# Attention taken by pairs of images and half of the heads, with the weighing in four crossed fp32 tiles

### Which function is being tuned?

```python
h = tok(x, W, b)                       # patches (32, 49, 768) @ W.T + b -> (32, 49, 256)
# attention on layernorm(h): 32 half-heads of 8 for q and k, 16 heads of 16 for v
att = einsum('bhtd,bhsd->bhts', q * hd**-0.5, k) / sqrt(hd)
att = softmax(where(causal, att, -inf))
att = att.reshape(B, 16, 2, T, T)
att = att[:, :, 0] - lambda_full * att[:, :, 1]
out = einsum('bhts,bhsd->bhtd', att, v)
out = out * rsqrt(mean(out * out, -1) + eps) * gamma * (1 - LAMBDA_INIT)
h = h + out @ w_proj
# h + top-2 of 16 experts (hidden 128) + sigmoid-gated shared expert (hidden 512), on layernorm(h)
```

### What does the change do?

A pair of slots no longer takes one image with all heads but the two images of a tile with half of the heads. The scores keep their count and shapes. The weighing becomes, for each pair of slots, 32 fp32 products of 49 rows by 17 columns (49 or 64 wide in the output's partitions) in the four crossed tiles of the array, where 8 products of 113 rows by 128 columns stood; they read the values where the first stage keeps them (`vst`, now 17 wide with a column of ones), so `vx`, its memsets and its two ScalarE copies per image are gone. Lambda is applied by GpSimd to the reciprocals, once per tile. The weighed sums are kept once per tile (one ScalarE copy of 113x544 in place of four of 64 or 49x272), and the reciprocal, the scaling and the difference are also taken once per tile. The weighing comes once for each pair of slots, two slots after the last one's exponentials, from four `PT` buffers. The later steps of a tile get new lags (the top-2 choice 18 slots after the tile's first slot, where it was 15, so the slot list ends at 87, where it ended at 84), new places in the engines' slot lists, and the projection writes bank 6 in place of bank 7.

```diff
-VW = 34
-VN = 64
+VW = 17
+VT = 2 * HP * VW
@@ lags
-        LAST = 84
+        QK, PART0, REST, PART1, PART2 = 2, 2, 3, 4, 5
+        RAW, RZ, NORM, MS, LOG, HEAD = 6, 6, 7, 8, 9, 9
+        AO, AOH, AOL, PROJ, H2 = 12, 12, 12, 13, 13
+        ROOT2, HN2, HN2T, H2T, LOW, GATE, LOGIT, TOP = 14, 14, 15, 15, 16, 16, 16, 18
+        TOPPED = 4 * (NT - 1) + TOP
+        LAST = TOPPED + 9
@@ GpSimd
+            def normalise(t):
+                pool.wait_ge(rz_done, t + 1)
...
+                G.tensor_tensor(wz[:].rearrange("p a m j -> p (a m) j"), rz[:].rearrange("p a m j -> p (a m) j"),
+                                bc(one_neglam[:].unsqueeze(1), [128, 2 * HP, 2]), ALU.mult).then_inc(weight_made, 1)
...
+                G.tensor_tensor(on[:].rearrange("p a m d -> p (a m) d"), raw[:].rearrange("p a m n -> p (a m) n")[:, :, 0:16],
+                                bc(wz[:].rearrange("p a m j -> p (a m j)").unsqueeze(2), [128, 4 * HP, 16]), ALU.mult).then_inc(on_done, 1)
@@ ScalarE
-            def vx_block(i):
...
-                for j in range(2):
-                    A.activation(vx[i % NVX][SLOT * j:SLOT * j + S, j, 0:HP * VW].rearrange("p (h t n) -> p h t n", h=HP, t=2)[:, :, :, 0:16],
-                                 vst[r:r + S, i // 2, :].rearrange("p (h t n) -> p h t n", h=HP, t=2), ACT.Copy,
-                                 scale=neglam[r:r + S, 0:1] if j else 1.0).then_inc(vx_made, 1)
-            def keep_weighed(i):
...
-                for jj in range(2):
-                    r = slice(SLOT * jj, SLOT if jj == 0 else JT)
-                    A.activation(raw[b][r], both_halves[r, :, :, 17 * jj:17 * jj + 17], ACT.Copy).then_inc(raw_kept, 1)
+            def keep_weighed(t):
+                act.wait_ge(weighed, 2 * t + 2)
+                need(act, on_done, t)
+                act.wait_ge(pool_init, 12)
+                A.activation(raw[0:JT].rearrange("p a m n -> p a (m n)"), pair[0:JT, :, 0:VT], ACT.Copy).then_inc(raw_kept, 1)
@@ TensorE, scores
                 for m in range(8):
+                    tok = slice((2 * n + m % 2) * S, (2 * n + m % 2 + 1) * S)
                     for b in range(2):
                         for jj in range(2):
-                            q = 8 * b + m
+                            q = 8 * b + 4 * v + m // 2
@@ TensorE, weighing
-            def weigh(u):
-                b, i = u % 2, u // 2
-                pe.wait_ge(exped, u + 1)
-                pe.wait_ge(vx_made, 2 * i + 2)
-                need(pe, raw_kept, 2 * i)
-                for m in range(4):
-                    h0 = (4 * b + m) * VW
-                    last = T.matmul(bank[4 + b][0:JT, m * 2 * VN:(m + 1) * 2 * VN].rearrange("p (j n) -> p j n", j=2), PT[b][:, m, 0:JT],
-                                    vx[i % NVX][:, :, h0:h0 + VN], start=True, stop=True)
-                last.then_inc(weighed, 1)
+            def weigh_pair(p):
+                t, v = divmod(p, 2)
+                pe.wait_ge(exped, 2 * p + 2)
+                pe.wait_ge(pads_set, 1)
+                if v == 0:
+                    need(pe, raw_kept, t)
+                for b in range(2):
+                    for m in range(4):
+                        q = 8 * b + 4 * v + m
+                        for x in range(2):
+                            for a in range(2):
+                                c = a ^ x
+                                row = slice(SLOT * a, SLOT * a + S)
+                                to = slice(SLOT * c, SLOT if c == 0 else JT)
+                                h0 = (q // 2 * 2 + c) * VW
+                                last = T.matmul(pair[to, a, q * VW:(q + 1) * VW], PT[(2 * p + b) % 4][row, m, to],
+                                                vst[row, t, h0:h0 + VW], start=True, stop=True)
+                last.then_inc(weighed, 1)
             def slot(u):
...
-                if 0 <= u - 2 < HALVES:
-                    weigh(u - 2)
+                if u % 2 == 0 and 0 <= u // 2 - 2 < IMAGES:
+                    weigh_pair(u // 2 - 2)
```

More of the change, by code:

```diff
@@ L28 @@
 IC = JT + 1
-NVX = 3
 PARTS = 6
@@ L199, in build @@
         bias = ea("bias", [TT, D])
-        vst = ea("vst", [128, NT, D])
-        vx = [ea(f"vx{n}", [JT, 2, HP * VW + VN - VW]) for n in range(NVX)]
+        vst = ea("vst", [128, NT, VT])
         sel_bf = ea("sel_bf", [128, 128], BF16)
@@ L216, in build @@
         Sm = [ea(f"Sm{n}", [128, 4, 2, SLOT]) for n in range(2)]
-        PT = [ea(f"PT{n}", [JT, 4, IC]) for n in range(2)]
-        on = ea("on", [128, 2, 8, 16])
+        PT = [ea(f"PT{n}", [JT, 4, IC]) for n in range(4)]
+        on = ea("on", [128, 2, 2 * HP, 16])
         att = [ea(f"att{n}", [128, 2, HP, 16]) for n in range(2)]
@@ L223, in build @@
         aT_l = ea("aT_l", [128, 2, 2, S], F32R)
-        raw = [ea(f"raw{n}", [128, 2, 8, 17]) for n in range(2)]
-        rz = [ea(f"rz{n}", [128, 2, 4, 2]) for n in range(2)]
+        raw = ea("raw", [128, 2, 2 * HP, VW])
+        rz = ea("rz", [128, 2, HP, 2])
+        wz = ea("wz", [128, 2, HP, 2])
         ms = ea("ms", [128, 2 * HP])
@@ L307, in build @@
         q_stacked, k_stacked = ([sem(f"{m}_stacked{n}") for n in range(2)] for m in "qk")
-        vx_made = sem("vx_made")
         scored, maxed, centred, turned, exped, weighed = (
             sem(n) for n in ("scored", "maxed", "centred", "turned", "exped", "weighed"))
-        raw_kept, rz_done, on_done, att_done = (
-            sem(n) for n in ("raw_kept", "rz_done", "on_done", "att_done"))
+        raw_kept, rz_done, weight_made, on_done, att_done = (
+            sem(n) for n in ("raw_kept", "rz_done", "weight_made", "on_done", "att_done"))
         sq_done, ms_done, ms2_done, ln_done, r0_done, newton = (
@@ L400, in products_before @@
             return min(max((u - 1 - lag) // 4 + 1, 0) + FIRST_QK, NQK)
-        LAST = 84
[L404 to L410, removed]
+        QK, PART0, REST, PART1, PART2 = 2, 2, 3, 4, 5
[3 more added lines that the diff above has]
+        TOPPED = 4 * (NT - 1) + TOP
+        FIRST_COUNT = (4 * (RG - 1) + TOP + 3) // 4 * 4 + 2
+        LAST = TOPPED + 9
+        ONE_HOT_AT = {FIRST_COUNT - 2: 0, TOPPED + 1: 1}
+        COUNT_AT = {FIRST_COUNT: 0, TOPPED + 2: 1}
+        KEEP_AT = {FIRST_COUNT: 0, TOPPED + 2: 1}
+        PLACE_AT = {FIRST_COUNT + 1: 0, TOPPED + 3: 1}
+        ROWS_AT = {FIRST_COUNT + 2: 0, TOPPED + 3: 1}
+        FIRST_AT = {**{FIRST_COUNT + 3 + 2 * i: i for i in range(RG)}, **{TOPPED + 4 + i: RG + i for i in range(5)}}
+        SECOND_AT = {FIRST_COUNT + 20 + i: i for i in range(RG)}
+        assert FIRST_COUNT + 20 + RG <= TOPPED + 4
         def counts_by(u):
@@ L537, in _ @@
             G.memset(woff[:], 0).then_inc(pool_init, 1)
[L538 to L541, removed]
+            G.memset(raw[:], 1.0).then_inc(pool_init, 1)
+            G.memset(one_neglam[:], 1.0).then_inc(pool_init, 1)
             for n in range(2):
@@ L572, in step, with difference @@
                     h_inverse_root(i)
[L574 to L587, removed]
+            def normalise(t):
+                pool.wait_ge(rz_done, t + 1)
+                pool.wait_ge(lam_step, 4)
+                need(pool, on_done, t)
+                G.tensor_tensor(wz[:].rearrange("p a m j -> p (a m) j"), rz[:].rearrange("p a m j -> p (a m) j"),
+                                bc(one_neglam[:].unsqueeze(1), [128, 2 * HP, 2]), ALU.mult).then_inc(weight_made, 1)
+                pool.wait_ge(weight_made, t + 1)
+                need(pool, att_done, t)
+                G.tensor_tensor(on[:].rearrange("p a m d -> p (a m) d"), raw[:].rearrange("p a m n -> p (a m) n")[:, :, 0:16],
+                                bc(wz[:].rearrange("p a m j -> p (a m j)").unsqueeze(2), [128, 4 * HP, 16]), ALU.mult).then_inc(on_done, 1)
+            def difference(t):
+                pool.wait_ge(on_done, t + 1)
+                o4 = on[:].rearrange("p a (m j) d -> p (a m) j d", j=2)
+                need(pool, ao_done, t - 1)
+                G.tensor_tensor(att_of(t), o4[:, :, 1, :], o4[:, :, 0, :], ALU.add).then_inc(att_done, 1)
             def att_of(t):
@@ L664, in slot @@
                     G.tensor_tensor(wsh_l[:, cols], wsh_raw[:, cols], wsh_h[:, cols].bitcast(F32), ALU.subtract).then_inc(wsh_lo, 1)
+                if (t := tile_at(u, LOW)) is not None:
+                    h2_low(t)
+                if (t := tile_at(u, HEAD)) is not None:
+                    head_norm(t)
+                if (t := tile_at(u, NORM)) is not None:
+                    normalise(t)
+                    difference(t)
+                    squares(t)
+                if u in FIRST_AT:
+                    scatter(0, FIRST_AT[u])
+                if (n := product_at(u, PART2)) is not None:
+                    part_2(n)
+                if u == TOPPED + 1:
+                    pool.wait_ge(logit_done, NT)
+                    G.tensor_tensor(ez[:], inverse_euler[:], logits[:, :, E], ALU.pow).then_inc(e_exp, 1)
+                if u in SECOND_AT:
```

(61 more changed lines are left out.)

90 lines of the change are left out of this document (29 added, 61 removed).

### What does the profiler show before the change?

One profiled execution on the slowest core, in us unless ns is written; L12 is line 12 of the kernel. 1 busy time (PEld: TensorE's weight loads), 2 busy tenths in 40 slices (PEclk: granted clock), 3 DMA queues, 4 the chain that ended last, 5 costly groups with the idle time before them and its releaser, 6 DMA issues.

```text
span 420.9 us, 10917 instructions
## 1 busy us (share of the span) xinstructions
PE 345.6 (82%) x3498; PEld 317.4 (75%) x3499; DVE 270.4 (64%) x676; ACT 219.3 (52%) x559; POOL 248.7 (59%) x425
## 2 busy tenths in 40 slices
PE   3979989799899999999887586999969879889820
PEld 3869979689799899888777485998868668667610
DVE  4688446567788888888766234629965446446366
ACT  4524435487777777777775274403644334334131
POOL 5766745036656666656888637887213655466453
PEclk9969999999999999999996889899979989899975
DMA  8512663555554245572000001777743333331096
GB/s 259 188 33 86 138 135 85 63 64 62 74 85 83 33 61 63 63 93 110 21 23 20 20 0 39 292 274 196 246 132 99 118 97 102 107 118 41 6 263 191
DMA packets 34387, 44.04 MB, mean 105 GB/s; under 512 B 4682, under 2 KB 29070, under 8 KB 33568
## 3 DMA queue, kind: packets, MB, share of 16 engines
q1 hardware_dynamic: 27118, 31.22, 33.7%
q10 hardware_dynamic: 3762, 5.72, 4.7%
q0 software_dynamic: 3456, 6.45, 4.5%
HBM read 23.46 MB, written 12.31 MB: 85 GB/s over the span
## 4 chain that ended last, share of the span: by engine, by line
PE 54%; DVE 15%; issue 12%; POOL 8%; DMA 5%; ACT 4%; SPq 1%; another core or an unknown queue 0%; POOLq 0%; DVEq 0%; ACTq 0%
PE bank L1239 20%; PE pair L1342 10%; PE bank L1331 5%; PE bank L1491 4%; PE bank L1453 3%; DMA xr<-xt 3%; PE bank L1251 2%; PE pair L1239 2%; DMA yt<-picked 2%; DVE smax L1028 2%; PE pair L1484 2%; POOL x_l L548 2%; PE bank L1320 2%; PE bank L1312 2%; POOL slots_x L636 1%
## 5 line engine op out<-in xcount | busy, mean ns | idle before, releaser
L1342 PE MATMUL pair<-vx,PT 113*113 113x128 f32 x512 | 71.6, 284 | 0.2
L1342 PEld LDWEIGHTS pair<-vx,PT 113*113 113x113 f32 x512 | 62.0, 183 | 1.5
L698 POOL DMA_INDIRECT picked<-by,bid x40 | 39.2, 981 | 38.2 <-DVE by L1215 32.0
L826 ACT ACTIVATE PT<-bank 113x456 f32<-113x456 f32 x64 | 35.0, 547 | 26.5 <-PE bank L1331 26.0
L1331 PE MATMUL bank<-cs,Sm 114*113 114x114 f32 x256 | 37.8, 272 | 6.7 <-DVE Sm L1036 6.0
L636 POOL DMA_INDIRECT slots_x<-hn2x,slot_u x32 | 35.1, 1096 | 9.9 <-issue 7.5
L1028 DVE TENSOR_REDUCE smax<-bank 128x8 f32<-128x392 f32 x64 | 35.3, 552 | 6.8 <-PE bank L1320 6.3
L1331 PEld LDWEIGHTS bank<-cs,Sm 114*113 114x113 f32 x256 | 32.3, 182 | 9.0 <-DVE Sm L1036 7.8
L1036 DVE TENSOR_TENSOR Sm<-bank,smax 128x392 f32<-128x392 f32 x64 | 36.3, 568 | 2.2
L1251 PE MATMUL bank<-wt_h,x_h 128*98 128x256 f32 x96 | 28.9, 301 | 7.7 <-DVE wt_l L945 6.5
L819 ACT ACTIVATE raw<-pair 64x272 f32<-64x272 f32 x64 | 25.1, 392 | 14.6 <-PE pair L1342 13.8
(11 more groups left out here) (195 smaller groups left out, 1096.0 us busy)
## 6 DMA issues: line engine op xcount, KB each, us to landing
bx<-slots_x SPq DMA_DIRECT2D x40, 128.5 KB, 2.2
Qs<-parts SPq DMA_DIRECT2D x48, 98.0 KB
Ks<-parts SPq DMA_DIRECT2D x48, 98.0 KB
we_raw<-we SPq DMA_DIRECT2D x4, 1024.0 KB, 5.4
xr<-xt ACTq DMA_DIRECT2D x13, 294.0 KB, 3.1
slots_x<-pad SPq DMA_DIRECT2D x17, 128.5 KB
we_d<-we SPq DMA_DIRECT2D x1, 2048.0 KB, 8.7
yt<-picked SPq DMA_DIRECT2D x10, 196.0 KB
```

What stands on the lines that cost most here:

```text
L698: G.indirect_dma_start(out=picked, out_offset=bass.IndirectOffsetOnAxis(ap=bid[q][:], axis=0), in_=by[q][:], in_offset=None, bounds_check= ...
L826: A.activation(PT[b][:].rearrange("p a t -> p (a t)"), bank[2 + b][0:JT, 0:4 * IC], ACT.Exp).then_inc(exped, 1)
L1342: last = T.matmul(bank[4 + b][0:JT, m * 2 * VN:(m + 1) * 2 * VN].rearrange("p (j n) -> p j n", j=2), PT[b][:, m, 0:JT], vx[i % NVX][:, :, ...
```

### How fast was the old version?

| | before |
|---|---|
| time, median of 3 | 421.91 us (416.91 to 429.91) |
| the profiled execution | 422.67 us, span 420.9 us |
| granted TensorE clock over the span | 0.938 |
| PE busy | 345.6 us (82%) |
| PE weight load busy | 317.4 us (75%) |
| VectorE busy | 270.4 us (64%) |
| ScalarE busy | 219.3 us (52%) |
| GpSimd busy | 248.7 us (59%) |
| 200 to 220 us (late attention slots) | PE 17.28 us, DVE 13.92 us, POOL 17.26 us busy of 20 |

### Faster or slower?

The edit cost 14.4% of the run time.

| | before | after |
|---|---|---|
| time, median of 10 | 424.72 us (416.91 to 433.23) | 481.7 us (476.21 to 500.18) |
| ratio after / before, quick executions | | 1.1436, 95% interval 1.1356 to 1.1517 |
| the profiled execution | 422.67 us, span 420.9 us | 478.74 us, span 476.9 us |
| granted TensorE clock over the span | 0.938 | 0.787 |
| PE / PEld busy | 345.6 / 317.4 us | 379.9 / 341.7 us |

The change made the kernel slower by 57 us. Executions of one kernel scatter by several per cent, so the ratio and its interval compare only those within 1.5% of each kernel's fastest, and the text gives the quickest execution beside the median where the two say different things. ScalarE does 44 us less, VectorE 8 us less, and TensorE is busy for 34 us more although it streams far fewer columns.

A forecast was written before the change was run, and what follows sets the result against it. TensorE was taken to set the pace, a VectorE loop close behind. About 10 tiles from 9.67 and some 2 from 9.17 to 8.5 us save 12 to 13 us; the tail adds 2 us: net 411 us, range 399 to 425.

The forecast's parts named there:

- What bounds the kernel: Attention stage: TensorE sets the pace at 9.67 us per tile; a loop through VectorE stands close behind at 9.17 us.
- the 8.5 us per tile for that loop after the change: VectorE's loop in attention: 8.1 us of work per tile, expected 8.5 us with its waits for fresh scores.
- The price of a small product: Weighing on TensorE: about 14 ns per small record, four side by side, so 128 records take 1.7 us per tile.
- The rival with serial tiles: Weighing: small fp32 tiles run one after the other, 7 us per tile against 4, giving 470 us; slower by over 2%: 0.13.
- The saving on TensorE, 2.3 us per tile: Weighing falls from 4 us to 1.7 us per tile, bringing TensorE down to about 7 us per tile.
- The clock: TensorE: a lower granted clock, if small products count as less work, would bring part of the slowdown to 470 us.
- ScalarE and GpSimd: ScalarE loses value copies and half its keeps, falling well behind; GpSimd's load in the last four tiles isn't lightened, nothing counted.
- The tail, plus 2 us: End of the kernel: the choice of experts comes 3 slots later, costing 2 us.

### Why was the prediction wrong?

The forecast was 411 us, 11 us faster; the kernel took 481.7 us against 424.72 us. **The main cause is the new order of waits, which put each tile's norm into the loop of the scores: with the tile's mean of squares taken one slot later and nothing else changed the kernel took 449.6 us, 32 of the 57 us less. The second cause is the small products, which cost another 17 us by the medians once the waits were mended, at least in part through TensorE's granted clock.** Both work in part through that clock: its mean over 80 to 300 us fell from 0.96 to 0.63, and it was 1.00 from 80 to 220 us before and between 0.59 and 0.77 in the windows of 20 us there after. The two causes in turn:

- The order of waits. The tile's norm chain (keep, reciprocal, scaling, difference, squares) starts behind ScalarE's part of the queries' and keys' product and ends ahead of VectorE's next row maxima, so it stands in the loop of the scores. TensorE was idle for 22.8 us waiting for the centred scores (6.0 us before), in pieces of up to 3.1 us, and a tile took 14.7 us. Taking the mean of squares one slot later, and nothing else, gave 449.6 us: 32 us back, with that wait down to 1.6 us. Keeping the sums ahead of the other product, alone, gave 462.5 us. Both together gave 448.4 us, so once the mean of squares is out of the loop the place of the keep is worth little more (quickest executions 445.2 and 439.4 us). With dense 113x128 products in the weighing the two edits together were worth more, 480.0 us down to 431.4 us.
- The small products. With both waits mended, replacing the 49x17 products by dense 113x128 ones gave 431.4 us in place of 448.4 us and a clock of 0.931 in place of 0.838, with more work on TensorE. The quickest executions of the two are 10 us apart, and up to 7 us can be pauses of TensorE for which the profile shows no wait, 12.0 us of them with small and 4.7 us with dense products between 80 and 300 us. With 28 us of useless dense work added behind the small products the kernel took 445.2 us, and the clock was 1.00 from 140 to 160 us where it had been 0.87: 19 of the 28 us came back as TensorE's other products got shorter. In the old schedule the small products alone made 471.8 us of 423.7 us, 443.0 us in the quickest of four executions, with a clock of about 0.8 in each.

From the kernel with both waits mended and dense products (431.4 us) to the kernel before (424.0 us) some 7 us are left; no run separated them. The trace points to the last tiles: TensorE waits for the second layernorm's result (`hn2x`) for 18.3 us in all, 16.3 us of it from 208 to 265 us, where it waited for 4.8 us before, while the first tile reaches that place only 1 us later. The effects do not add: dense products in the changed schedule with its waits as they were gave 480.0 us (quickest 470.1 us), little better than the changed kernel (quickest 476.2 us).

With dense products in the new schedule the clock fell in most tiles behind TensorE's idle time of 2 to 3 us. The Trainium skill says in "TensorE: Matmul & The Clock Gate", Part 1, that a gate sets the array's clock by how busy the engine has been, and the trace agrees for this idle part. With small products in the old schedule TensorE was busy for 18.97 of 20 us at a mean clock of 0.59 and for 18.79 of 20 us at 0.50, so the busy time of the profile does not tell what keeps this clock up.

Step by step:

- *What bounds the kernel.* "TensorE sets the pace, a loop through VectorE stands close behind" was right for the kernel before. The first step that failed is the 8.5 us per tile for that loop after the change: VectorE's busy time (8.1 us) plus 0.4 us of waits. A tile took 14.7 us. VectorE's busy time did not grow, but it stood idle for GpSimd's squares (40.7 us over the kernel) and for TensorE; that the new lags put the tile's norm in front of the next row maxima was not looked at.
- *The price of a small product.* Forecast as 14 ns per record from the crossed bf16 scores and the 17-column gate product; measured as 16 ns at full clock. The four tiles do run side by side: one after the other was priced at 55 ns each. The rival with serial tiles at 470 us was wrong in its mechanism, though near in its time.
- *The saving on TensorE, 2.3 us per tile.* Two weighings of 1.05 us stand for about 4 us: 1.9 us saved, at full clock. This step held only at that clock. At half clock they take 1.8 us each, and the other products of the tile get longer as well (six products for queries and keys 0.33 us apart in place of 0.19 us).
- *The clock.* The prediction named a lower clock in one clause as a partial way to the slow side, and set it aside because the crossed score tiles ran at full clock. This is the second step that failed, a term put at nothing: the clock over the span went from 0.938 to 0.787. In the kernel before, those score tiles (0.41 us per image) stood among dense products, and the change replaced 4 us of dense products per tile.
- *ScalarE and GpSimd.* ScalarE lost 44 us of work, as said; it was worth nothing that shows, since it stood idle for other engines (62.9 us for the transposes alone, 26.0 us before). GpSimd's work for the norm stayed about the same, as said, but nothing was counted for the place where its result is waited for.
- *The tail, plus 2 us.* Not visible beside the rest. The mended kernel with dense products, which took some 7 us more than the kernel before, suggests that it was put too low; that was not tested.

### What carries over to other kernels?

When a pipeline's lags are changed, walk the new loop once: for each engine's list, ask which entry now stands in front of the next pacing operation and what it waits for. Here one lag of one slot, on an operation of 0.42 us, was worth 32 us. When dense products are replaced by small ones, count not only their time but what may become of the clock: price the change at both clock levels, since a product that is cheaper by itself can make every other product dearer. And compare more than one execution: one kernel here ranged from 443.0 to 477.5 us.

### What did the runs show of the hardware?

- Small fp32 products in crossed 64-row tiles (49 rows, 17 columns) pass at 16 ns per record at the full clock, 28 ns at the half one. The Trainium skill states in "TensorE: Matmul & The Clock Gate", Part 1, a floor of about 25 ns from start to start; here 64 records in 1.05 us are below it, and the measurement decides.
- A busy TensorE does not by itself hold its clock or bring it back: 18.79 of 20 us busy at 0.50 with small products in the old schedule, and 19.14 of 20 us at 1.00 with 0.88 us of dense products behind each pair's small ones. Adding 28 us of dense work that nobody reads left the time about where it was (445.2 us and 448.4 us). Once lost, the clock can stay low with that dense work too: behind 4.81 us of idle time it was 0.50 from 240 to 260 us, with TensorE busy for 19.46 of 20 us.
- A change between 64-row tiles and the whole array costs some 0.14 us, by an estimate from groups of 16 small and 2 dense records, which took 0.76 us in place of 0.48 us. Four such alternations per pair in place of one made the kernel 38 us slower by the medians (482.9 us and 445.2 us, beside 419.2 us and 427.6 us for the kernel before) and 29 us by the quickest executions (470.4 us and 441.5 us).
- With the small products, which bring TensorE's records from 3498 to 5034, pauses of up to 7.61 us appeared, most of them inside groups of products with nothing in the code to wait for: 18.9 us from 80 to 300 us in the profiled execution of the small products in the old schedule, 12.0 us with them in the new schedule with its waits mended, but one pause of 1.0 us in the changed kernel itself. What makes them was not tested; the supply of instructions is one possibility.
